# A four-layer transformer stack: fused norms and roundings, and inverse sums applied by a diagonal in two attentions

## The diff under test

Norms become a class whose engine parts run inside the following expert stage (or the last feed-forward), the output norms of layers two and three too. The small stages that set the null key and the masks are dissolved into neighbours. The maximum is spread by one matmul that takes the cell itself, broadcast, against the identity. Some roundings of inputs move from ScalarE to GpSimd, the averages over images from VectorE to a tree of additions on GpSimd, the sum of the f1 weights from ScalarE to VectorE. Ternary rounding takes two passes (a bound, then a bound on the write to 16-bit floats in units of 2^-24) in place of three. In the attention of layers one and two (the second and third) GpSimd builds a diagonal of the inverse sums, and the turning matmul multiplies by it in place of the identity. GpSimd rounds three pieces per pair of heads, so that all 24 fall in the attention of layer two. Cut to its core:

```diff
+class RowNorm:
...
+    def vector(self, dve):
+        c, link = self.c, chain(dve, self.linked)
+        mv, rstd = c.ln_mv[:, 0, :], c.ln_rstd[:, 0:1]
+        link(dve.bn_stats(c.ln_stats[:, 0, :], self.src))
+        dve.bn_aggr(mv, c.ln_stats[:, 0, :]).then_inc(self.var_ready, 1)
+        dve.wait_ge(self.std_ready, 1)
+        link(dve.reciprocal(rstd, rstd))
+        dve.tensor_scalar(self.dst, self.src, mv[:, 0:1], rstd, ALU.subtract, ALU.mult).then_inc(self.normed, 1)
+        dve.wait_ge(self.normed, 1)
+        if self.into is not None:
+            gate, row_gain, row_bias = self.into
+            xn, x = self.dst, c.x[:, 0, :]
+            link(dve.tensor_tensor(xn, xn, c.row(row_gain)[0:S], ALU.mult))
+            if row_bias is not None:
+                link(dve.tensor_tensor(xn, xn, c.row(row_bias)[0:S], ALU.add))
+            link(dve.scalar_tensor_tensor(x, xn, gate[0:S], x, ALU.mult, ALU.add))
+        if self.dst_t is not None:
+            dve.wait_ge(self.turned, 2)
+            dve.tensor_copy(self.dst_t[:, 1, :], c.psum[:, 1, 0:S]).then_inc(self.dve_took, 1)
...
+def norm_signals(norms):
+    return [f"{name}{n}" for n in range(len(norms)) for name in RowNorm.SIGNALS]
+
...
-def spread_peak(c, dve, link, pe_done, count, own, diagonal, diag_ready, amax, bank=SIDE):
-
-    dve.tensor_scalar(diagonal, c.ident[:, :], own, None, ALU.mult).then_inc(diag_ready, 1)
-    dve.wait_ge(pe_done, count)
-    link(dve.tensor_reduce(amax, c.psum[:, bank, SPREAD], AX.X, ALU.max))
+def spread_peak(c, pe, own, bank=SIDE):
+
+    return pe.matmul(c.psum[:, bank, SPREAD], own.broadcast_to([P, P]), c.ident[:, :], start=True, stop=True)
...
+        if len(ap.shape) == 4:
...
-    MIX = ["dve", "act", "dve", "act", "dve", "act", "dve", "dve"]
+    MIX = ["dve", "act", "dve", "pool", "dve", "act", "dve", "dve"]
...
-                spread_peak(c, dve, link, spread_done, n_spread[0], own_cell, c.diagonal, diag_ready, amax[which])
+                if between is not None:
+                    between()
+                dve.wait_ge(spread_done, n_spread[0])
+                link(dve.tensor_reduce(amax[which], c.psum[:, SIDE, SPREAD], AX.X, ALU.max))
...
-            for p in range(PAIRS):
-                at = slice(2 * p * M, 2 * (p + 1) * M)
-                if p % 2 == 1:
-                    key.take(c, dve, "dve", p, 1)
-                dve.tensor_reduce(c.l0_avg[:, :, 2 * p:2 * p + 2],
-                                  big[:, :, at].rearrange("p k (b m) -> p k b m", m=M), AX.X, ALU.add)\
-                   .then_inc(averaged, 1)
+            key.take(c, dve, "dve", 1, 1)
+            dve.wait_ge(c.landed["weights_f"], 16)
+            dve.tensor_reduce(c.t_sums[:, 5:6], raw["f1"], AX.X, ALU.add, apply_absolute_value=True)\
+               .then_inc(f1_summed, 1)
+            key.take(c, dve, "dve", 3, 1)
             dve.wait_ge(totals, 4)
-            dve.wait_ge(averaged, PAIRS)
-            link(dve.tensor_scalar(flat(c.l0_avg), flat(c.l0_avg), 1.0 / M, None, ALU.mult))
             scales(5, 7, 2).then_inc(scaled, 1)
 
         @block.scalar
...
+        images = big[:, :, :].rearrange("p o (b m) -> p (o b) m", m=M)
+        n = M
+        while n > 1:
+            at = n - n // 2
+            link(pool.tensor_tensor(images[:, :, 0:n // 2], images[:, :, 0:n // 2], images[:, :, at:n], ALU.add))
+            n = at
...
-def round_weights(eng, link, w, out, inverse, raised):
-
-    width = raised.shape[1]
+def round_weights(eng, link, w, out, inverse):
+
+    width = 1024
     for lo in range(0, w.shape[1], width):
-        hi = min(lo + width, w.shape[1])
-        t = raised[:, 0:hi - lo]
-        link(eng.tensor_scalar(t, w[:, lo:hi], inverse, MAGIC, ALU.mult, ALU.add))
-        link(eng.tensor_scalar(t, t, MAGIC + 1.0, MAGIC - 1.0, ALU.min, ALU.max))
-        last = eng.tensor_scalar(out[:, lo:hi], t, -MAGIC, 1.0, ALU.add, ALU.mult)
-        if hi < w.shape[1]:
+        t = w[:, lo:min(lo + width, w.shape[1])]
+        link(eng.tensor_scalar(t, t, inverse, 1.0 / UNIT, ALU.mult, ALU.min))
+        last = eng.tensor_scalar(out[:, lo:lo + t.shape[1]], t, -1.0 / UNIT, 1.0, ALU.max, ALU.mult)
+        if lo + width < w.shape[1]:
             link(last)
     return last
 
...
-            def add_halves(i):
-
-                at = tokens(i)
-                if i >= G:
-                    dve.wait_ge(added, i - G + 1)
+            def add_halves(n):
+
+                at = slice((n % 2) * HT, (n % 2 + 1) * HT)
+                if n >= 2:
+                    dve.wait_ge(added, HG * (n - 1))
                 dve.tensor_tensor(a.fs[:, at], a.fused[:, 0, at], a.fused[:, 1, at], ALU.add).then_inc(fs_ready, 1)
 
             add_halves(0)
             for i in range(N + 3):
-                if i + 1 < N:
-                    add_halves(i + 1)
+                if i in (1, 7, 11):
+                    add_halves((1, 7, 11).index(i) + 1)
                 if i < N:
                     dve.wait_ge(scores, i + 1)
...
                     pe.wait_ge(attn, 2 * p + h + 1)
                     for n in range(full):
                         lo = n * width
-                        last = pe.transpose(c.psum[0:width, TURNED[h], n * S:(n + 1) * S],
-                                            a.exp[:, 2 * (p % RING_X) + h, lo:lo + width], c.ident[0:S, 0:S])
+                        last = pe.matmul(c.psum[0:width, TURNED[h], n * S:(n + 1) * S],
+                                         a.exp[:, 2 * (p % RING_X) + h, lo:lo + width],
+                                         a.diag[:, 2 * (p % 2) + h, :], start=True, stop=True)
                     last.then_inc(turned, 1)
...
             for p in range(PR):
                 pool.wait_ge(inverted, p + 1)
                 for h in range(2):
-                    x = a.exp[:, 2 * (p % RING_X) + h, 0:keys]
-                    pool.tensor_scalar(x, x, a.rsum[:, 2 * p + h:2 * p + h + 1], 1.0, ALU.mult, ALU.mult)\
-                        .then_inc(attn, 1)
+                    if p >= 2:
+                        pool.wait_ge(turned, 2 * p + h - 3)
+                    pool.tensor_scalar(a.diag[:, 2 * (p % 2) + h, :], c.ident[0:S, 0:S],
+                                       a.rsum[:, 2 * p + h:2 * p + h + 1], 1.0, ALU.mult, ALU.mult).then_inc(attn, 1)
                 if ffn is not None:
                     if p == 0:
                         pool.wait_ge(ffn.scaled, 1)
-                    for _ in range(2):
+                    for _ in range(3):
                         next(ffn.rounding)
 
         @block.scalar
...
-    with c.stage("l2_null", "null_set") as (block, (null_set,)):
-        @block.tensor
-        def _(pe):
-            keep(c, pe, 7, 8)
-
-        @block.vector
-        def _(dve):
-            dve.memset(a.mask[:, 0:1], 0.0).then_inc(null_set, 1)
-            dve.memset(a.exp[:, :, KEYS:], 0.0).then_inc(null_set, 1)
-            dve.tensor_scalar(a.mask[:, 1:KEYS], c.mask8, 1.0, -MASKED, ALU.subtract, ALU.mult).then_inc(null_set, 1)
-            dve.tensor_copy(a.k_t[:, :, 0:1], spread(c.col("null_k"), INNER // P).rearrange("p a b -> p b a"))\
-               .then_inc(null_set, 1)
+    def null_and_mask(dve):
+        dve.memset(a.mask[:, 0:1], 0.0)
+        dve.memset(a.exp[:, :, KEYS:], 0.0)
+        dve.tensor_scalar(a.mask[:, 1:KEYS], c.mask8, 1.0, -MASKED, ALU.subtract, ALU.mult)
+        dve.tensor_copy(a.k_t[:, :, 0:1], spread(c.col("null_k"), INNER // P).rearrange("p a b -> p b a"))
+
     tiles = []
...
-    with c.stage("l3_rows", "masks", "scaled") as (block, (masks, scaled)):
-        @block.tensor
-        def _(pe):
-            keep(c, pe, 7, 10)
-
-        @block.scalar
-        def _(act):
-            act.activation(a.mask, c.mask8, ACT.Copy, scale=-MASKED, bias=MASKED).then_inc(masks, 1)
-
-        @block.vector
-        def _(dve):
-
-            dve.tensor_scalar(a.text, c.text8, 0.25, None, ALU.mult).then_inc(scaled, 1)
-            dve.wait_ge(scaled, 1)
-            dve.tensor_scalar(a.masked, c.ident[0:S, 0:S], a.text, None, ALU.mult).then_inc(masks, 1)
+    def masks(dve, link):
+        link(dve.tensor_scalar(a.text, c.text8, 0.25, None, ALU.mult))
+        dve.tensor_scalar(a.mask, c.mask8, -MASKED, MASKED, ALU.mult, ALU.add)
+        link(dve.tensor_scalar(a.masked, c.ident[0:S, 0:S], a.text, None, ALU.mult))
...
-                W.link(W.pool.tensor_scalar(t, t, c.t_sums[:, 12 + i:13 + i], MAGIC, ALU.mult, ALU.add))
+                W.link(W.pool.tensor_scalar(t, t, c.t_sums[:, 12 + i:13 + i], 1.0 / UNIT, ALU.mult, ALU.min))
                 yield
-                W.link(W.pool.tensor_scalar(t, t, MAGIC + 1.0, MAGIC - 1.0, ALU.min, ALU.max))
-                yield
-                W.link(W.pool.tensor_scalar(q[:, lo:lo + BANK], t, -MAGIC, 1.0, ALU.add, ALU.mult))
+                W.link(W.pool.tensor_scalar(q[:, lo:lo + BANK], t, -1.0 / UNIT, 1.0, ALU.max, ALU.mult))
                 yield
     W.rounding = rounding()
...
```

(158 more changed lines are left out.)

272 lines of the change are left out of this document (84 added, 188 removed).

## The program it belongs to

```python
def bitnet_linear(x, W, b):                      # layer 0, seven of them
    w_scale = jnp.maximum(jnp.mean(jnp.abs(W)), 1e-05)
    qW = jnp.sign(W) * (jnp.abs(W) > 0.5 * w_scale).astype(W.dtype)
    i_scale = jnp.maximum(jnp.max(jnp.abs(x)), 1e-08) / 127.0     # over the whole batch
    qx = jnp.clip(jnp.round(x / i_scale), -128.0, 127.0)
    return jnp.einsum('...i,oi->...o', qx, qW) * (w_scale * i_scale) + b

avg_img = jnp.mean(image_embeds, axis=1, keepdims=True)           # layer 0

attn = jax.nn.softmax(sim, axis=-1)              # layers 1 (8 heads) and 2 (16 heads)
out = jnp.einsum('bhij,bhjd->bhid', attn, vh)
...
wq = jnp.clip(jnp.round(w * scale), -1.0, 1.0) / scale            # layer 3 feed-forward
xq = jnp.clip(jnp.round(x * scale), -128.0, 127.0) / scale        # scale = 127 / row maximum
gate = jax.nn.silu(_bitlinear(x, w_gate)); up = _bitlinear(x, w_up)
return _bitlinear(gate * up, w_down)

x = x + jnp.tanh(g_xattn[i]) * xattn_i(_layernorm(x, axis=-1), ctx, ...)
x = x + jnp.tanh(g_ffn[i]) * ffn_i(_layernorm(x, axis=-1), ...)
```

## The kernel as it stood

| what | value |
|---|---|
| measured, median of 3 | 449.83 us (446.07 to 449.92) |
| profiled execution | 449.01 us; span of its slowest core 447.2 us |
| spans of the cores | 437.4 to 447.2 us |
| busy: TensorE, VectorE, ScalarE, GpSimd | 377.3, 286.8, 201.7, 81.1 us |
| 50 to 75 us: TensorE, VectorE, ScalarE busy; granted clock | 15.24, 17.69, 18.64 of 25 us; 0.70 |
| 320 to 330 us (attention of layer two): TensorE, GpSimd busy | 9.89, 9.04 of 10 us |
| 350 to 360 us: TensorE, GpSimd busy | 6.84, 8.78 of 10 us |

### Profiler output for the unedited kernel

One profiled execution on the slowest core, in us unless ns is written; L12 is line 12 of the kernel. 1 busy time (PEld: TensorE's weight loads), 2 busy tenths in 40 slices (PEclk: granted clock), 3 DMA queues, 4 the chain that ended last, 5 costly groups with the idle time before them and its releaser, 6 DMA issues. The chain is left out here.

```text
span 447.2 us, 8514 instructions; the slowest of 8 cores (437.4 to 447.2 us)
## 1 busy us (share of the span) xinstructions
PE 377.3 (84%) x2998; PEld 287.4 (64%) x2998; DVE 286.8 (64%) x1163; ACT 201.7 (45%) x469; POOL 81.1 (18%) x132
## 2 busy tenths in 40 slices
PE   1787567998687998989889999998998686999884
PEld 0553334886386887854468999535467656986773
DVE  4779874998846899967544996441654546906043
ACT  1186976874439649314543201324642433221531
POOL 1013605870000000000130000000781735000000
PEclk9999576999978999999999999989999898999997
DMA  8998032019980466491000189993000000000000
GB/s 183 324 322 266 6 88 103 0 36 333 326 273 1 179 235 245 177 348 43 0 1 1 35 303 325 343 343 155 2 3 2 0 1 1 2 1 1 0 4 9
DMA packets 6211, 56.17 MB, mean 126 GB/s; under 512 B 1128, under 2 KB 1592, under 8 KB 2712
## 3 DMA queue, kind: packets, MB, share of 16 engines
q1 hardware_dynamic: 6168, 55.62, 37.2%
HBM read 55.52 MB, written 0.10 MB: 124 GB/s over the span
## 5 line engine op out<-in xcount | busy, mean ns | idle before, releaser
L152 PE MATMUL psum<-ident_b,ones_b 128*128 128x128 bf16 x961 | 66.5, 228 | 12.4 <-PEq L93 5.9
L152 PEld LDWEIGHTS psum<-ident_b,ones_b 128*128 128x128 bf16 x961 | 60.0, 102 | 19.7 <-issue 8.6
L1280 PEld LDWEIGHTS psum<-xn_t,slots 128*128 128x128 f32 x544 | 65.2, 194 | 1.8
L1280 PE MATMUL psum<-xn_t,slots 128*128 128x100 f32 x544 | 65.0, 276 | 0.0
L1298 PE MATMUL psum<-slots,work 128*100 128x256 f32 x208 | 52.5, 396 | 6.8 <-ACT work L1335 3.2
L1564 POOL TENSOR_SCALAR work<-work 100x362 f32<-100x362 f32 (+1 forms) x24 | 14.5, 617 | 213.0 <-DVE work L1631 212.5
L1298 PEld LDWEIGHTS psum<-slots,work 128*100 128x100 f32 x208 | 33.6, 173 | 17.9 <-issue 5.0
L1990 DVE SCALAR_TENSOR_TENSOR work<-work 128x128 f32<-128x128 f32 x200 | 43.3, 284 | 0.1
L282 ACT ACT_TABLE_LOAD x20 | 25.7, 1283 | 17.6 <-PEq L93 17.4
L499 PE MATMUL psum<-work 128*128 128x361 f16 (+1 forms) x96 | 26.0, 435 | 5.4 <-ACT slots L478 3.0
L1679 ACT ACTIVATE work<-psum 128x100 f32<-128x100 f32 (+5 forms) x41 | 15.3, 421 | 22.7 <-PE psum L205 22.7
(11 more groups left out here) (398 smaller groups left out, 735.9 us busy)
## 6 DMA issues: line engine op xcount, KB each, us to landing
slots<-in_f_experts SPq DMA_DIRECT2D x8, 2048.0 KB, 11.5
slots<-in_f_experts SPq DMA_DIRECT2D x8, 1536.0 KB, 7.7
slots<-in_l SPq DMA_DIRECT2D x2, 2048.0 KB, 13.2
slots<-in_f SPq DMA_DIRECT2D x2, 2048.0 KB, 13.5
slots<-in_l SPq DMA_DIRECT2D x1, 4074.0 KB, 23.1
ctx_all_t<-in_l SPq DMA_DIRECT2D x1, 2624.0 KB, 22.1
ctx_all_t<-in_ctx_t SPq DMA_DIRECT2D x4, 541.5 KB, 9.5
slots<-in_w SPq DMA_DIRECT2D x1, 2048.0 KB, 24.2
```

Source lines behind the costliest of these rows:

```text
L152: pe.matmul(c.psum[:, bank, 0:P], c.ones_b[:, :], c.ident_b[:, :], start=True, stop=True)
L1280: last = pe.matmul(c.psum[:, bank, j * S:(j + 1) * S], w[:, k, (f0 + j) * P:(f0 + j + 1) * P], c.xn_t[:, k, :], start=(k == 0), stop=(k == ...
```

## A guess before measuring

Different engines bound different places: VectorE and ScalarE the front, TensorE attention, dependent chains the norms and last feed-forward. Gains of 6, 5, 1, 1, 1.5, 0 and 1.7 were summed to 16 us: 449.8 - 16 = 434 us, range 425 to 443.

## On the chip

New time over old: 1.098, so slower.

The changed kernel takes 493.05 us (median of 4, 491.76 to 493.65) against 449.45 us for the kernel before (446.07 to 449.92): a ratio of 1.098, 95% interval 1.093 to 1.104. The forecast was 434 us. All eight cores are longer, 486.9 to 489.8 us, where they had been 437.4 to 447.2. In some executions the cores of one die show a lower granted clock and the time is longer, whatever the kernel; every time given here is of executions without that, which leaves of the kernel before, run again beside the experiments, 8 executions of 11 (445.2 to 450.1 us, median 447.4), and one experiment 2 of 3.

A forecast was written before the change was run, and what follows sets the result against it.

The forecast's parts named there:

- the third rounding pass per pair of heads: Layer two's attention: it takes back on GpSimd the time saved by diagonals, and TensorE is full; gain nothing.
- The strongest way to the other side: GpSimd's tree and moved rounds run late, contend with VectorE: 12 us lost, gain 8, 454 us; slower 0.02.
- the 617 ns of a scaling: GpSimd's time per head before the change, to become a 100x100 product of some 250 ns.
- The front of layer zero: Layer zero to about 71 us: diagonals, hand-overs, averages, rounds and f1 sum leave or move; gain 5 us in all.
- Layer zero's attention and feed-forward: Attention has fewer VectorE additions but is bound by TensorE, 1 us; feed-forward loses two diagonals, 1 us.
- The gaps between norms, two small stages and the last feed-forward: Six norm boundaries, about 3 us, and two stages, some 1.5 each, go: 6 us; last feed-forward loses 1.7 us.
- The diagonal of inverse sums: Attention of layers one and two: cheaper on GpSimd, equally many matmuls; gain 1.5 us in layer one, nothing in two.

The follow-up runs named there:

- experiment 2: Not a run's label: in "one experiment 2 of 3", one unnamed experiment keeps 2 of its 3 executions, those without the lower granted clock.

## Looking back

### Why the prediction was wrong

The direction was wrong, and the step that failed is the price of GpSimd's passes, a term that the prediction put at nothing. Of layer two's attention it said that the third rounding pass per pair of heads "takes the time back on GpSimd, and TensorE is full: nothing", and its sum has no term for the rounding in layer zero. A zero in both places needs the new passes at the price of the old ones, 0.61 to 0.69 us for 128x512; the prediction named no price for them. They took 1.93 and 2.00 us.

**The main cause.** In the new two-pass rounding each pass joins a multiply with a bound (multiply and minimum; maximum and multiply). On 128x512 GpSimd needed 1.93 or 2.00 us for every pass that joined a bound with a multiply or an add, and 0.61 to 0.69 us for one that joined multiply with multiply, multiply with add, add with multiply, or minimum with maximum. With these pairs swapped, over the same numbers and in as many passes, and with a multiply by one added to the three input roundings that had a single operation, the changed kernel took 441.9 us in place of 493.05. That is the whole loss of 43.6 us to the kernel before, and 1.6% under that kernel (ratio 0.984, 0.974 to 0.994). With mixed pairs put into the kernel before, over ordinary numbers, the two passes went from 0.61 to 1.93 us and that kernel from 447.4 to 479 or 480 us. So the cause is shown in both directions, and neither the small numbers nor the amount of work is needed to explain it. Why GpSimd treats such pairs otherwise, no run shows.

**Where it hit.** Layer zero accounts for 24.2 us, the difference between swapping the pairs beside layer two's attention alone (466.1 us) and everywhere (441.9). Rounding the large weights f1 and f2 took 12 passes of 3.6 or 3.7 us in place of 1.1 or 1.2, and the tree of additions for the averages came 13.3 us behind them. TensorE, VectorE and ScalarE stood idle from about 98 to 122.8 us at the stage's end. Layer two's attention accounts for the other 26.9 us: 0.67 us of diagonals and three passes of 1.93 or 2.00 us made 6.8 us a pair of heads, where the kernel before had 2.7. The granted clock of TensorE was 0.51 there (1.2 GHz), where TensorE waited for GpSimd in seven of the eight pairs (9.2 us in all), and 1.00 with the pairs swapped. At that clock TensorE looks busy for 35.7 of 40.9 us, while GpSimd, 39.2 of 40.9, set the pace.

**The strongest way to the other side** was named: the tree and the work moved to GpSimd run late and hold up the feed-forward behind attention, for 454 us; slower in any way had a chance of 2%. The hold-up is what happened in layer zero, but its reason was not seen. The kernel before had a warning in its own GpSimd rows: a 100x512 pass that only multiplies took 1.57 us while 128x512 passes with two operations took 0.61 to 0.69. A single operation is another slow form: an input rounding of 128x722 took 2.8 us, and 1.27 with a multiply by one added. The forecast drew on one duration of GpSimd, the 617 ns of a scaling, and never asked why two passes of one width differed by a factor of 2.5. A range of 425 to 443 us left no room for a new form of instruction whose duration no row had.

**A pass on GpSimd has no single rate.** The Trainium skill, GPSIMD Engine Reference, section 4.1 (Engine selection), rates elementwise work of one input on GpSimd as "roughly line-rate". The measurement decides between the pairs: 128x512 at 0.61 us is 1.2 ns a column, at 2.00 us 3.9 ns. The clamp that the Trainium skill writes in FP8 and Floating Point Precision, section FP32 → FP8 Conversion, "`tensor_scalar(min M, max -M)` (also on GpSimd)", is one of the fast pairs here, 0.61 us.

The other terms of the sum can be read from the kernel with the pairs swapped, as medians over the eight cores of each kernel's profiled execution; they are the work of many edits at once, and no run took them apart.

**The front of layer zero** was sized at 5 us and gave 7.6 (its end moved from 70.6 to 63.0 us). **Layer zero's attention and feed-forward** were sized at 2 us; that stretch went from 57.5 to 56.5, but cores of one kernel differ there by up to 4.5 us, so no gain is shown.

**The gaps between norms, two small stages and the last feed-forward** were sized at 7.7 us and gave 5.8: 3.0 between layer two's last inverse and layer three's attention, 2.8 from there to the end, and nothing between the first router and layer one's attention, 90.5 us in both. The gap of 0.54 us between two norms fell to 0.04.

**The diagonal of inverse sums** was wrong in a second step. The transposes ("turns") of the exponentials against a diagonal in place of the identity were to "stay as many matmuls of the same size". Building one was put at some 250 ns and took 349. The transposes doubled, 96 recorded matmuls for 48 turns in layer two, and the turning of a pair of heads went from 1.01 to about 1.5 us. In layer two, with the rounding made cheap, TensorE was busy for 23.76 of 23.80 us and a pair took 3.0 us against 2.7: the forecast's zero was a loss of some 2.5 us (8 times 0.3, an estimate from these rows). In layer one 1.5 us were to be gained and 0.9 were lost: its four pairs start over 7.9 us, and over 7.0 in the kernel before and with the diagonals undone. Undoing the diagonals did not make the whole kernel faster (443.5 us, 441.6 to 448.0, against 441.9, 438.5 to 442.1), since GpSimd with three passes and the full scaling then needs 3.3 us a pair in layer two. By this estimate the diagonals are some 5 of the 8 us between 434 and 442; the rest was not taken apart.

### What to carry to other kernels

Before work is moved to GpSimd or recast there, find a row for the exact pair of operations; a pass fewer can cost three times as much, and `min` then `max`, or a multiply padded with a multiply by one, was the cheap form. Look at where the moved work must be finished: here GpSimd cost nothing while it had slack, and past that the other engines stood idle up to the end of its stage, 25 us in layer zero. A transpose against the identity does not turn into a scaling for nothing: as a float32 product it was two recorded matmuls in place of one.

### What the runs showed of the hardware

On GpSimd, `tensor_scalar` over 128x512 float32 took 0.69 us (multiply by a per-row scalar, then add or multiply) and 0.61 us (minimum and maximum; add and multiply), but 2.00 us (multiply by a per-row scalar, then minimum) and 1.93 us (maximum then multiply; minimum then multiply; maximum then add). A lone multiply took 2.8 us over 128x722 and 1.27 us with a second multiply by one behind it. From 512 to 1024 columns the mixed passes grew by 3.3 ns a column ((3.71 - 2.00) / 512), the cheap ones by 0.8 ((1.12 - 0.69) / 512). Numbers in units of 2^-24, and writing them as 16-bit floats, cost nothing measurable: 0.61 us either way. TensorE's granted clock was 0.50 where it stood empty behind GpSimd (110 to 120 us), and 0.50 in layer two's attention (340 to 380 us), where it waited for GpSimd in seven of the eight pairs of heads, 9.2 us in all; with the pairs swapped it was 1.00 there.
